# Projecting the last batch of an attention layer from fifteen of its sixteen heads, and adding the sixteenth head from SBUF

## The edit

In the last pass, at its last head, SyncE loads the first 128 rows of the last batch's heads (eight heads), four copies of the last 16 rows of `Wo`, and `rest` of the first three chunks, all into buffers that the feed-forward branch and the earlier projections have finished with. Once the fifteenth head is stored, it loads the other 112 rows. `rest` of the last chunk stays in SBUF and isn't stored. TensorE projects chunks 2 and 3 from fifteen heads, waits for the sixteenth, adds it from `heads` in SBUF by products of 16 rows, and does the same for chunks 0 and 1. Each chunk has two PSUM banks of its own, eight in all; the adds are 128x512 instead of 128x256.

```diff
@@ -71,6 +71,7 @@
 SPLIT_AT = 2 * len(BURSTS) + 4
 VISITS_PER_ROUND = ((4, 2, 2), (3, 3, 2), (6, 5, 5))
 K_LAST = FT - 2
+LAST_ORDER = (2, 3, 0, 1)
 
 
 def stage_parts(layer):
@@ -762,8 +763,10 @@
         y = sb("y", [P, TT, D], F32)
         bv_wide = y[:, 0].rearrange("p (k n) -> p k n", k=DT)
 
-        last_headsT = probs[:, :, 0:DT * C].rearrange("p r (k n) -> p r k n", k=DT)
-        last_y = probs[:, :, DT * C:DT * C + TT * D].rearrange("p r (t d) -> p r t d", t=TT)
+        last_headsT = h1_hi[:].bitcast(F32).rearrange("p (r k) n -> p r k n", k=DT)
+        last_y = h1_lo[:].bitcast(F32).rearrange("p (r t) (h d) -> p r t h d", r=CB, h=2)
+        wo_last = headsT[:, 0, 0:D]
+        y_last = probs[:, :, 0:TT * D]
 
         ps_s = ctx.enter_context(nc.psum_tensor("ps_s", [P, 2, 2, C], F32))
         ps_o = ctx.enter_context(nc.psum_tensor("ps_o", [P, C], F32))
@@ -778,7 +781,8 @@
         xT_split = sem("xT_split")
         x_loaded = sem("x_loaded")
         y_loaded = sem("y_loaded")
-        last_loaded = [sem(f"last_loaded{r}") for r in range(CB)]
+        last_loaded = sem("last_loaded")
+        last_y_loaded = sem("last_y_loaded")
         bv_spread = sem("bv_spread")
         bias_made = sem("bias_made")
         bias_ready = sem("bias_ready")
@@ -803,8 +807,8 @@
         rest_ready = sem("rest_ready")
         rest_stored = sem("rest_stored")
         y_stored = sem("y_stored")
-        last_done = sem("last_done")
-        last_ready = sem("last_ready")
+        last_done = [sem(f"last_done{r}") for r in range(CB)]
+        last_ready = [sem(f"last_ready{r}") for r in range(CB)]
 
         v_src = scratch["v"].rearrange("c p (h t d) -> c p h t d", h=H, t=TT)
         out_rows = scratch["heads"].rearrange("(g d) n -> g d n", d=DH)
@@ -812,6 +816,8 @@
         rest_out = scratch["rest"].rearrange("(b r t p) d -> b r p t d", b=B, p=P, t=TT)
         heads_src = scratch["heads"].rearrange("(b k p) (r n) -> b r p k n", b=B, p=P, n=C)
         y_out = out.rearrange("b (r t p) d -> b r p t d", p=P, t=TT)
+        last_banks = ((ps_s[:, 0, 0], ps_s[:, 0, 1]), (ps_s[:, 1, 0], ps_s[:, 1, 1]),
+                      (ps_f[:, 0], ps_f[:, 1]), (ps_y[:].rearrange("p t d -> p (t d)"), ps_o[:]))
         block = ctx.enter_context(nc.Block())
 
         @block.sync
@@ -831,6 +837,31 @@
                 sp.wait_ge(heads_ready, HEADS * i + (j + 1))
                 for c in range(CB):
                     sp.dma_start(out_rows[HEADS * i + j, :, c * C:(c + 1) * C], heads[32 * c:32 * c + DH, u]).then_inc(heads_stored[u], 16)
+
+            def load_last(k, rows):
+                src = scratch["heads"].rearrange("(b k p) (r n) -> b k p r n", b=B, p=P, n=C)[B - 1, k, 0:rows]
+                sp.dma_start(last_headsT[0:rows, :, k], src).then_inc(last_loaded, 16)
+
+            def begin_last():
+                for u in range(2):
+                    sp.wait_ge(heads_stored[u], 16 * CB * ((G - H // 2) // 2 + 1))
+                    sp.sem_inc(turn_begun, 1)
+                sp.wait_ge(rest_stored, 16 * PASSES)
+                sp.sem_inc(turn_begun, 1)
+                sp.wait_ge(group_done, number_of(PASSES - 1, THIRD, 0))
+                sp.sem_inc(turn_begun, 1)
+                load_last(0, P)
+                for c in range(CB):
+                    sp.dma_start(wo_last[32 * c:32 * c + DH], a["Wo"][D - DH:D]).then_inc(last_loaded, 16)
+                for r in range(CB - 1):
+                    sp.dma_start(last_y[:, r].rearrange("p t h d -> p (t h) d"), rest_out[B - 1, r]).then_inc(last_y_loaded, 16)
+
+            def end_last():
+                sp.wait_ge(heads_stored[0], 16 * CB * (G // 2 + 1))
+                sp.sem_inc(turn_begun, 1)
+                sp.wait_ge(heads_stored[1], 16 * CB * (G // 2))
+                sp.sem_inc(turn_begun, 1)
+                load_last(1, P - DH)
 
             def one_pass(b, r, last):
 
@@ -856,6 +887,8 @@
                         sp.wait_ge(pv_done, STEPS * i + (KT * (j + 1) + PBUF))
                         sp.sem_inc(turn_begun, 1)
                         load_v(HEADS * i + (j + 2), u)
+                    if j == HEADS - 1 and last:
+                        begin_last()
                     if j >= 1:
                         store_head(i, j - 1)
                     if j == 1 and not last:
@@ -867,6 +900,9 @@
                         sp.wait_ge(projected_used, 2 * (i - CB) + 2)
                         sp.sem_inc(turn_begun, 1)
                         sp.dma_start(y_out[b - 1, r], y[:]).then_inc(y_stored, 16)
+                if last:
+                    end_last()
+                    return
                 sp.wait_ge(group_used, 2 * number_of(i + 1, FIRST, 0))
                 sp.sem_inc(turn_begun, 1)
                 sp.dma_start(rest_out[b, r], rest[:]).then_inc(rest_stored, 16)
@@ -893,15 +929,10 @@
                 for r in range(CB):
                     one_pass(b, r, b == B - 1 and r == CB - 1)
 
-            sp.wait_ge(rest_stored, 16 * (PASSES + 1))
-            for u in range(2):
-                sp.wait_ge(heads_stored[u], 16 * CB * (G // 2 + 1))
-            for r in range(CB):
-                sp.dma_start(last_headsT[:, r], heads_src[B - 1, r]).then_inc(last_loaded[r], 16)
-                sp.dma_start(last_y[:, r], rest_out[B - 1, r]).then_inc(last_loaded[r], 16)
-            for r in range(CB):
-                sp.wait_ge(last_ready, TT * (r + 1))
-                sp.dma_start(y_out[B - 1, r], last_y[:, r]).then_inc(y_stored, 16)
+            for r in LAST_ORDER:
+                sp.wait_ge(last_ready[r], 2)
+                sp.sem_inc(turn_begun, 1)
+                sp.dma_start(y_out[B - 1, r], y_last[:, r].rearrange("p (t d) -> p t d", t=TT)).then_inc(y_stored, 16)
             sp.wait_ge(y_stored, 16 * (NC + 1))
 
         @block.scalar
@@ -1028,16 +1059,36 @@
 
             pe.wait_ge(group_used, 2 * number_of(PASSES, FIRST, 0))
             pe.wait_ge(projected_used, 2 * (PASSES - CB))
-            pe.wait_ge(raw_ready, G + 2)
-            for r in range(CB):
-                pe.wait_ge(last_loaded[r], 32)
+            pe.wait_ge(last_loaded, 16 * (2 + CB))
+
+            def project_last(r, bank):
+
+                for n in range(2):
+                    t = 2 * bank + n
+                    for k in range(DT):
+                        rows = slice(0, P if k < DT - 1 else P - DH)
+                        nc.tensor.matmul(last_banks[r][bank][:, n * D:(n + 1) * D], last_headsT[rows, r, k, t * P:(t + 1) * P], wo[rows, k],
+                                         start=(n == 0 and k == 0), stop=False)
+
+            def last_head(first, second):
+
                 for t in range(TT):
-                    if r > 0:
-                        pe.wait_ge(last_ready, TT * (r - 1) + t + 1)
-                    bank = (ps_f[:, 0, 0:D], ps_f[:, 1, 0:D], ps_y[:, 0], ps_o[:, 0:D])[t]
-                    for k in range(DT):
-                        last = nc.tensor.matmul(bank, last_headsT[:, r, k, t * P:(t + 1) * P], wo[:, k], start=(k == 0), stop=(k == DT - 1))
-                    last.then_inc(last_done, 1)
+                    for r in (first, second):
+                        at, n = slice(32 * r, 32 * r + DH), t % 2
+                        last = nc.tensor.matmul(last_banks[r][t // 2][:, n * D:(n + 1) * D], heads[at, 1, t * P:(t + 1) * P], wo_last[at],
+                                                start=False, stop=n == 1)
+                        if n == 1:
+                            last.then_inc(last_done[r], 1)
+
+            for first, second in (LAST_ORDER[:2], LAST_ORDER[2:]):
+                for r in (first, second):
+                    for bank in range(2):
+                        if last_banks[r][bank] is last_banks[CB - 1][1]:
+                            pe.wait_ge(raw_ready, G + 2)
+                        project_last(r, bank)
+                if first == LAST_ORDER[0]:
+                    pe.wait_ge(heads_ready, G)
+                last_head(first, second)
 
         @block.gpsimd
         def _(pool):
@@ -1153,11 +1204,18 @@
                 one_pass(i, i >= CB, last=i == PASSES - 1)
             for piece in range(PIECES):
                 invert(PASSES - 1, HEADS - 1, piece)
-            for r in range(CB):
-                for t in range(TT):
-                    bank = (ps_f[:, 0, 0:D], ps_f[:, 1, 0:D], ps_y[:, 0], ps_o[:, 0:D])[t]
-                    dve.wait_ge(last_done, TT * r + t + 1)
-                    nc.vector.tensor_tensor(last_y[:, r, t], bank, last_y[:, r, t], ALU.add).then_inc(last_ready, 1)
+            dve.wait_ge(group_used, 2 * number_of(PASSES, FIRST, 0))
+            dve.wait_ge(last_y_loaded, 16 * (CB - 1))
+            for first, second in (LAST_ORDER[:2], LAST_ORDER[2:]):
+                for bank in range(2):
+                    for r in (first, second):
+                        dve.wait_ge(last_done[r], bank + 1)
+                        if r == CB - 1:
```

(5 more changed lines are left out.)

## What the kernel has to compute

```python
B, N, D, H = (4, 2048, 256, 16)                       # Dh = D // H = 16
xn = _layernorm(x, axis=-1)
q, k, v = split(xn @ Wq + bq), split(xn @ Wk + bk), split(xn @ Wv + bv)
q, k = _rope(q), _rope(k)
weights = softmax(einsum('bhnd,bhmd->bhnm', q, k) / sqrt(D), axis=-1)
inter = einsum('bhnm,bhmd->bhnd', weights, v)
inter = inter.transpose(0, 2, 1, 3).reshape(b, n, d)
attn = inter @ Wo + bo
x = x + attn + ffn(xn)                                # ffn: three layers, +-1 weights, relu between
```

## Where the time went without the edit

| What | Before |
|---|---|
| Time, median of three executions | 2670.1 us (2668.63 to 2672.14) |
| The profiled execution | 2669.19 us |
| Its span in the profile | 2667.4 us |
| TensorE matmul busy | 2568.3 us (96%) |
| ScalarE busy | 2098.9 us (79%) |
| VectorE busy | 977.1 us (37%) |
| L934, score products, two of 50 rows x 512 columns side by side, x4096 | busy 868.1 us, mean 439 ns of one |
| L1097, VectorE operation on 128x512 from PSUM, x32 | busy 22.5 us, mean 746 ns of one |
| Load of `probs<-heads_t`, 512 KB, issue to landing, median of 4 | 7.4 us |
| Store of `out_y<-probs`, 512 KB, issue to landing, median of 4 | 2.9 us |
| Store of one quarter of a head, `heads_t<-heads`, 32 KB, median | 1.7 us |

### Profiler output for the unedited kernel

The page is one execution under the profiler, slowest core; times in us unless marked ns, Lnnn a source line. Parts: engine busy times, 40 slices in busy tenths (PEclk is TensorE's granted clock), DMA queues, the critical chain, the costliest instruction groups (busy, mean ns, idle before and its releaser), DMA issues.

```text
span 2667.4 us, 49128 instructions
## 1 busy us (share of the span) xinstructions
PE 2568.3 (96%) x20679; PEld 1332.6 (50%) x20679; DVE 977.1 (37%) x1669; ACT 2098.9 (79%) x2341; POOL 299.4 (11%) x267
## 2 busy tenths in 40 slices
PE   6883999999999999999999999999999999999997
PEld 5662454444544454544545454545445454545444
DVE  7772324342334233243334233243324333233423
ACT  6883888888888878788887878787887878787883
POOL 6882000000000000000000001000000001000000
PEclk9996999999999999999999999999999999999998
DMA  9995112111112212121212112121212112122203
GB/s 283 294 292 151 42 45 61 53 58 46 56 45 65 63 47 70 52 77 52 78 44 76 55 49 70 50 76 53 80 45 76 51 51 71 50 73 58 77 27 115
DMA packets 235390, 211.83 MB, mean 79 GB/s; under 512 B 146848, under 2 KB 191648, under 8 KB 228768
## 3 DMA queue, kind: packets, MB, share of 16 engines
q1 hardware_dynamic: 226720, 200.29, 25.5%
q10 hardware_dynamic: 8448, 8.39, 1.0%
HBM read 132.08 MB, written 76.55 MB: 78 GB/s over the span
## 4 chain that ended last, share of the span: by engine, by line
PE 89%; issue 1%; SPq 1%; DMA 0%; DVE 0%; POOLq 0%; POOL 0%
PE ps_o L949 36%; PE ps_f L982 27%; PE ps_s L934 24%; PE ps_y L997 2%; SPq L824 0%; PE ps_f L1039 0%; DMA probs<-rest_sum_d 0%; PE ps_y L1039 0%; DMA bo<-in_bo 0%; PE ps_o L1039 0%; SPq L827 0%; PE ps_y L1024 0%; DVE sums L1079 0%; DMA heads_t<-heads 0%; SPq L724 0%
## 5 line engine op out<-in xcount | busy, mean ns | idle before, releaser
L914 ACT ACTIVATE probs<-ps_s 128x1024 f32<-128x1024 f32 x2048 | 1929.9, 1034 | 468.2 <-PE ps_s L934 466.0
L949 PE MATMUL ps_o<-probs,v_ones 128*32 128x512 f32 x8192 | 1011.2, 600 | 0.0
L934 PE MATMUL ps_s<-q_rows,k_rows 50*128 50x512 f32 x4096 | 868.1, 439 | 29.4 <-DMA q_rows<-row_shift 28.6
L934 PEld LDWEIGHTS ps_s<-q_rows,k_rows 50*128 50x128 f32 x4096 | 365.2, 184 | 697.8 <-ACT probs L914 600.5
L982 PE MATMUL ps_f<-h_hi,ffn_w 64*128 64x512 f32 x2048 | 409.6, 393 | 0.0
L949 PEld LDWEIGHTS ps_o<-probs,v_ones 128*32 128x32 f32 x8192 | 200.6, 108 | 417.8 <-issue 295.0
L982 PE MATMUL ps_f<-h_lo,ffn_w 64*128 64x512 f32 x2048 | 408.6, 391 | 0.0
L1103 DVE COPY raw<-ps_f 128x512 f32<-128x512 f32 x256 | 164.8, 685 | 551.6 <-PE ps_f L982 551.6
L1058 POOL TENSOR_TENSOR heads<-heads,sums 128x512 f32<-128x512 f32 x64 | 82.2, 1285 | 2143.2 <-DVE sums L1079 2143.2
L1079 DVE RECIPROCAL sums<-sums 128x128 f32<-128x128 f32 x256 | 226.6, 924 | 1.7
L982 PEld LDWEIGHTS ps_f<-h_lo,ffn_w 64*128 64x128 f32 x2048 | 198.2, 186 | 34.6
(11 more groups left out here) (97 smaller groups left out, 1363.7 us busy)
## 6 DMA issues: line engine op xcount, KB each, us to landing
k_rows<-k_parts SPq DMA_DIRECT2D x128, 256.0 KB
q_rows<-q_parts SPq DMA_DIRECT2D x384, 64.0 KB
q_parts<-parts SPq DMA_DIRECT2D x32, 512.0 KB, 6.9
k_parts<-parts SPq DMA_DIRECT2D x32, 512.0 KB, 7.6
k_rows<-k_parts SPq DMA_DIRECT2D x128, 128.0 KB
x_chunk<-in_x ACTq DMA_DIRECT2D x16, 512.0 KB, 8.5
xn_d<-xn_t SPq DMA_DIRECT2D x16, 512.0 KB, 8.0
v_heads<-v_sb SPq DMA_DIRECT2D x16, 512.0 KB, 7.3
```

What stands on the lines that cost most here:

```text
L914: nc.scalar.activation(probs[:, s % PBUF, half * 2 * C:(half + 1) * 2 * C], ps_s[:, half].rearrange("p c n -> p (c n)"), ACT.Exp, scale=SC ...
L934: last = nc.tensor.matmul(ps_s[:, half, w], k_rows[rows, u, t * P:(t + 1) * P], q_rows[rows, u, half], start=True, stop=True)
L949: last = nc.tensor.matmul(ps_o[32 * c:32 * c + 2 * DH], v_ones[:, u, t], probs[:, s % PBUF, c * C:(c + 1) * C], start=(t == 0), stop=(t == ...
```

## A guess before measuring

A serial chain after the last weighing bounds the end; without store and reload, TensorE ends at 2648.8 to 2652.3, plus about 2 us of VectorE and 3.5 to 4.5 of stores. Predicted 2658.1 us, range 2655.0 to 2662.5.

## Measured

Change in run time: -0.28%.

| | Before | After |
|---|---|---|
| Time, median of 12 executions | 2670.74 us (2668.63 to 2673.41) | 2662.97 us (2660.96 to 2666.38) |
| Ratio after to before, 95% interval | | 0.9972 (0.9964 to 0.9980) |
| The profiled execution | 2669.19 us | 2663.98 us |
| Its span | 2667.4 us | 2662.2 us |
| End of the last weighing | 2631.53 us | 2633.66 us |

The kernel became 7.8 us faster by the medians, 0.28%. The two profiled executions reached the end of the last weighing 2.1 us apart. So this point wanders from one execution to the next by as much as the two differ, and the tail is the quantity to compare: it shrank by 7.3 us.

The account below looks back on a forecast made before the run.

Parts of the forecast that it names:

- the landing of the second load of heads: Before projection: fifteenth head in DRAM at about 2626, remaining 0.9 MB landed at about 2631, as the weighing ends.
- a serial chain: After the last weighing: sixteenth head made by 2638.02, stored, everything reloaded until 2647.10, projected, last add at 2664.03, end 2667.4.
- everything: In the kernel before, ahead of the projection: the whole reload was said to be back by 2647.10 us.
- the 375 GB/s of one stretch of 2 us: Queue from the output store at 2614.65: store and early loads, some 3.1 MB, were to take 8.5 us at this rate.
- The 4 to 5 us of the load: Second load of heads, after the fifteenth head is stored: estimated time for the remaining 0.9 MB.
- the load is just in time: At the weighing's end: second load lands at about 2631, so TensorE stays busy and keeps its full clock.
- the 6.9 predicted: Projection of chunks 2 and 3 from fifteen heads: 16 matmuls of 0.43 us take 6.9 us, to 2638.5.
- its way to no gain: Second load several us late, TensorE idle, clock at 0.50 for the whole tail; kernel about 2674 us; same 0.08, slower 0.02.
- The 128-row matmuls cost 0.43 us each: Projection on TensorE at full clock: eight records, four matmuls, take 1.73 us, so one costs 0.43 us.
- The 16-row products of two chunks run side by side: Adding the sixteenth head on TensorE: eight products cost 1.7 us if two run side by side, 3.4 us if not.
- the 2655.4 that it expected: End of the span: expected point within 2654.5 to 2658.5, 12.0 us less than before.
- The 2666 of its slow case: Tail with the clock at 0.50 throughout: 40 slots of 0.86 us end at 2666, kernel about 2674 us.

## Review

### Why the prediction was wrong in its size and right in its direction

The prediction was 2658.1 us, 12.0 us less than before, with a range of 2655.0 to 2662.5 us. The time came to 2662.97 us, 7.8 us less: just outside the range on the slow side. The step that failed is the landing of the second load of heads; what it cost was 2.7 us of an idle TensorE and 1.9 us of a lower clock.

**What bounds the end (right but for one reading).** The prediction said that after the last weighing a serial chain sets the time: make the sixteenth head, store it, load everything back until 2647.10 us, project, store. With the store and the reload off that chain, the tail from the end of the last weighing to the end of the span went from 35.9 us to 28.5 us. But "everything" is a misreading: at 2647.10 only the first chunk, 1 MB of 4 MB, had landed, and the rest came in beside the projection (337 GB/s still from 2653 to 2656 us). So a smaller reload alone saved 3.0 us of waiting, as measured below, and not the time of 4 MB.

**The main cause of the gain.** TensorE projects fifteen heads while VectorE and GpSimd make the sixteenth, and that head no longer travels to DRAM and back: the projection begins 2.7 us after the weighing instead of 15.7. An experiment split this. With the early loads, the eight banks and the wide adds kept, but the sixteenth head stored and reloaded before the projection, the projection began 12.7 us after the weighing, the tail was 33.3 us and the kernel took 2667.1 us beside 2669.3 us of the kernel before. The changed kernel run beside them had a tail of 28.4 us and took 2662.5 us. So, by the tails of one trace each, about 2.6 us of the 7.4 us are the small reload, the banks and the adds, and 4.8 us are the overlap and the round trip left out, less what the 16-row products cost. These two were not parted. Of the 13.0 us by which the projection starts sooner, 5.7 are given back behind that start, which leaves the 7.3 us: the 16-row products cost 1.9 us twice, VectorE's last adds reach 1.2 us further behind TensorE than before (1.65 against 0.44 us, since two chunks finish together), and the last store ends 4.4 us behind the last add instead of 3.4, with another store issued just ahead of it. The 128-row matmuls take 16.0 us where they took 16.4: each kernel runs some of them at the low clock.

**The step that failed: the landing of the second load.** The prediction had the fifteenth head in DRAM 5.5 us before the weighing ends and the 0.9 MB load of the other 112 rows at 4 to 5 us, so landed about when the weighing ends, with TensorE never idle and its clock never down. The head was in DRAM 3.9 us before the end of weighing, and the load took 6.3 us. The head was late by the queue ahead of it: from the issue of the output store to the head's landing the prediction had 11.4 us, 8.5 of them for 3.1 MB at the 375 GB/s of one stretch of 2 us, and it took 12.9 us, with the DMA engines at 311 GB/s. With 1.5 MB of loads taken from ahead of it, its store landed 5.4 us after its first issue instead of 7.9. The 4 to 5 us of the load had no row behind them. Measured were 1.4 us in which nothing moved, 3.9 us of transfer at 233 GB/s, and 1.0 us to the semaphore. The landing was 2.5 us after the weighing. The plan, "the load is just in time", had no slack for errors of 1.6 and 1.8 us. The Trainium skill, "DMA: Bandwidth & Descriptors", section "Anatomy of one DMA", describes a fixed part of about 2.0 us beside the transfer; it does so for another issue path, and the 1.4 and 1.0 us of this load, 2.4 us together, come near it.

**What that cost.** Two terms. First the gap of 2.7 us. Second, the granted clock fell to 0.50 (1.2 GHz) at about 2637.6 us, 1.3 us after TensorE had resumed, and stayed there until about 2641.0; chunks 2 and 3 took 8.84 us instead of the 6.9 predicted. Together that is 4.6 us, as much as the tail of 28.5 us misses the predicted 23.9. The prediction had named this as its way to no gain, a late second load and the clock at 0.50, but for the whole tail; the clock was low for most of the first eight matmuls only. Both terms were shown on the chip:

| Kernel | Projection starts after the weighing | Chunks 2 and 3 | Tail | Median |
|---|---|---|---|---|
| The changed kernel, run again | 2.6 us | 8.9 us | 28.4 us | 2662.5 us |
| 1.5 MB of loads moved behind the second load | 0 | 7.1 us | 24.2 us | 2658.7 us |
| Three unused matmuls in the gap | 2.8 us | 6.9 us | 26.6 us | 2661.1 us |

With the three loads of `rest`, 1.5 MB, issued behind the second load of heads instead of ahead of the fifteenth head's store, the load lands 1.8 us before the weighing ends, the clock stays at full speed, and the tail is nearly the one that was predicted (24.2 against 23.9 us; the kernel took 2658.7 us, 10.6 less than the kernel before beside it). With the gap kept but filled with work, only the clock's share comes back: the first eight matmuls take 3.47 us instead of 5.38. The Trainium skill, "TensorE: Matmul & The Clock Gate", Part 1, section "What's actually happening", says that the clock follows how busy TensorE has been recently; the traces agree in that the clock fell after the gap, 1.3 us after work had resumed in one execution and as it resumed in the other, and did not fall where the gap was filled.

**Terms that were right.** The 128-row matmuls cost 0.43 us each at full clock (eight records in 1.73 us), as in the rows of before. The 16-row products of two chunks run side by side: the eight of two chunks take 1.9 us, where 1.7 us was predicted for side by side and 3.4 us for one after another. VectorE finishes 1.7 us after TensorE (2 us predicted), and the last store ends 4.4 us after the last add (3.5 to 4.5 predicted). The sixteenth head was ready 6.5 us after the weighing and made nobody wait: the late start hid it here, and in the kernel with the loads moved it was ready at 2638.64, before its first product at 2639.20.

**Sums that do not come out as written.** From TensorE's end at 2648.8 to 2652.3, 2 us of VectorE and 3.5 to 4.5 us of stores give 2654.3 to 2658.8, where the prediction wrote 2654.5 to 2658.5, and the 2655.4 that it expected needs 4.6 us of stores. The 2666 of its slow case is 34.4 us behind the weighing's end, so it holds nothing for the late load that it assumes. None of this bears on the miss of 4.6 us.

**What stays open.** Why the second load ran at 233 GB/s on the mean of its transfer, when the early loads moved 311 GB/s and the reload of the kernel before 375 in its stretch from 2647 to 2649 us, was not tested. The trace shows a slow start: in steps of 0.18 us it moved 23 to 102 GB/s for the first 0.9 us, rose to 421 and then ran at some 270. It moves 112 rows of 8 KB, and no other load of this size is in the traces. What sets the moment at which the clock falls stays open as well.

### What to carry to other kernels

When a change feeds a busy engine by a load that waits for a store, write down the queue ahead of that store: a transfer that is needed late should be issued late, even where its buffer is free early. A load planned to land just as the engine falls free needs slack (here 1.8 us was enough), because in this kernel a miss on TensorE was paid twice, 2.7 us as idle time and 1.9 us in clock. After removing a round trip from a serial tail, look for the next store and reload that moves into its place.

### What the runs showed of the hardware that was not expected

- A TensorE gap of 2.6 to 2.7 us was enough for the granted clock to fall to 0.50. In one execution it fell 1.3 us after the engine had resumed, with TensorE busy again, and in another as the engine resumed (0.92 in the quarter of a us from 2636.0, work from 2636.19); the first eight matmuls took 5.38 us in both. In the kernel before, idle from 2631.53 us on, it was 1.00 up to 2634, 0.90 from 2634 to 2635 and 0.50 from 2635 until after the projection had begun at 2647.24.
- Small stores landed the later the more load bytes stood ahead of them. Four stores of 32 KB took a median of 6.0 us to land behind 2.5 MB, 3.8 us behind 1 MB, and 1.7 us in the kernel before, with no load ahead. The changed kernel's DMA issues (size of one, median us to landing):

```profile
h_hi<-heads_t SPq DMA_DIRECT2D x1, 1024.0 KB, 5.8
h_hi<-heads_t SPq DMA_DIRECT2D x1, 896.0 KB, 6.3
...
heads_t<-heads SPq DMA_DIRECT2D x4, 32.0 KB, 6.0
```

- fp32 products of 16 rows at two row positions ran side by side: a pair of records started every 0.21 us (2645.44, 2645.65, 2645.87, 2646.08), the pace of one record of a 128-row product alone (eight in 1.73 us).
